# A second expert layer routed batch by batch inside the attention ahead of it

**Profiler page.** The page is one execution under the profiler, slowest core; times in us unless marked ns, Lnnn a source line. Parts: engine busy times, 40 slices in busy tenths (PEclk is TensorE's granted clock), DMA queues, the critical chain, the costliest instruction groups (busy, mean ns, idle before and its releaser), DMA issues. The chain is left out here.

```text
span 3274.2 us, 75243 instructions
## 1 busy us (share of the span) xinstructions
PE 2920.0 (89%) x32152; PEld 1862.0 (57%) x32152; DVE 1661.4 (51%) x3756; ACT 1152.2 (35%) x1955; POOL 422.3 (13%) x269
## 2 busy tenths in 40 slices
PE   5999899899988629997999999999999999999548
PEld 3766767676767527775444454444544454445536
DVE  3656666665656412222566545655466545654401
ACT  2332323232322101101455534554355534553111
POOL 1232222222222241111000000000000000000041
PEclk9999999999999659998999999999999999999569
DMA  5233232323232522213000001000100000000523
GB/s 168 47 53 51 51 58 44 56 46 59 43 59 40 183 90 77 85 48 111 2 1 1 1 1 39 1 1 1 39 1 1 1 1 26 1 1 10 188 71 108
DMA packets 371966, 152.61 MB, mean 47 GB/s; under 512 B 285018, under 2 KB 359749, under 8 KB 371633
## 3 DMA queue, kind: packets, MB, share of 16 engines
q1 hardware_dynamic: 344882, 103.12, 14.2%
q10 hardware_dynamic: 20992, 33.56, 3.0%
q0 software_dynamic: 5760, 11.12, 1.0%
HBM read 88.04 MB, written 63.67 MB: 46 GB/s over the span
## 5 line engine op out<-in xcount | busy, mean ns | idle before, releaser
L1198 ACT ACTIVATE at_E<-at_ring,at_ntop 128x1024 f32<-128x1024 f32 x512 | 570.2, 1114 | 726.4 <-DVE at_ntop L1261 726.4
L1261 DVE TENSOR_REDUCE at_ntop<-at_ring 128x1 f32<-128x1024 f32 x512 | 602.9, 1219 | 238.5 <-PE at_ring L1368 238.5
L1368 PE MATMUL at_ring<-at_Q,at_K 64*128 64x512 f32 x2048 | 510.3, 617 | 5.0 <-ACT at_E L1198 2.6
L1398 PE MATMUL at_mix<-at_E,at_Vs 128*64 128x512 f32 x2048 | 495.9, 605 | 0.1
L1368 PEld LDWEIGHTS at_ring<-at_Q,at_K 64*128 64x128 f32 x2048 | 176.7, 186 | 333.2 <-issue 148.8
L1398 PEld LDWEIGHTS at_mix<-at_E,at_Vs 128*64 128x64 f32 x2048 | 124.1, 136 | 184.0 <-issue 156.8
L458 DVE TENSOR_TENSOR dl_part<-dl_TB,dl_blk 128x1 f32<-128x1 f32 (+14 forms) x480 | 148.9, 310 | 133.6 <-DMA dl_blk<-dl_g_blocks 123.5
L1040 PE MATMUL m_bank<-m_w,m_hid 128*128 128x256 f32 (+1 forms) x896 | 198.4, 380 | 0.7 <-DVE m_hid L950 0.7
L1268 DVE RECIPROCAL at_rsum<-at_esum 128x2 f32<-128x2 f32 x256 | 42.1, 165 | 301.4 <-ACT at_E L1198 301.4
L355 ACT ACTIVATE dl_sq<-dl_low 128x1024 f32<-128x1024 f32 x32 | 32.7, 1023 | 422.4 <-PE dl_low L544 422.4
L1022 PE MATMUL m_bank<-m_rowsT,m_w 128*128 128x320 f32 (+1 forms) x768 | 179.6, 395 | 0.9 <-DVE m_rowsT L935 0.9
(11 more groups left out here) (169 smaller groups left out, 4036.3 us busy)
## 6 DMA issues: line engine op xcount, KB each, us to landing
dl_g_blocks<-dl_G SPq DMA_DIRECT2D x64, 256.0 KB, 4.0
m_w<-L_ffn_W ACTq DMA_DIRECT2D x16, 1024.0 KB, 7.7
m_w<-L_ffn_w ACTq DMA_DIRECT2D x16, 1024.0 KB, 7.9
dl_t_blocks<-dl_TB SPq DMA_DIRECT2D x32, 256.0 KB, 2.5
m_x_all<-x SPq DMA_DIRECT2D x16, 512.0 KB, 8.3
slots<-dl_empty SPq DMA_DIRECT2D x25, 260.0 KB, 9.7
m_rows<-slots SPq DMA_DIRECT2D x8, 650.0 KB, 4.2
dl_x_ln<-L_attn_x SPq DMA_DIRECT2D x64, 64.0 KB, 3.8
```

Source lines behind the costliest of these rows:

```text
L1198: act.activation(E[:, i], ring[(2 * g + h) % 3][:].rearrange("p i s -> p (i s)"), ACT.Exp, bias=ntop[:, i:i + 1], accum_out=esum[:, i:i + ...
L1261: dve.tensor_reduce(ntop[:, i:i + 1], ring[(2 * g + h) % 3][:].rearrange("p i s -> p (i s)"), AX.X, ALU.max, negate=True).then_inc(ntop_ok, 1)
L1368: last = pe.matmul(ring[(2 * g + h) % 3][:, q], K[HEAD[h], n % 2, t * P:(t + 1) * P], Q[HEAD[h], n % 2, q * 512:(q + 1) * 512], start=True ...
L1398: last = pe.matmul(mix[HEAD[h], q], Vs[:, i], E[:, i, q * 512:(q + 1) * 512], start=(t == 0), stop=(t == TB - 1))
```

**Timings so far.**

| what | value |
| --- | --- |
| time, median of 3 runs | 3269.46 us (3265.29 to 3274.08) |
| profiled execution | 3275.95 us, span 3274.2 us |
| TensorE matmul busy | 2920.0 us, 89% of the span |
| VectorE busy | 1661.4 us, 51% |
| ScalarE busy | 1152.2 us, 35% |
| GpSimd busy | 422.3 us, 13% |
| mean granted TensorE clock | 0.943 of full speed |

**Computes.**

```python
# attention, softmax over the queries (axis 2 of bhqk)
q = einsum('bsd,hpd->bhsp', x, q_w) + q_b      # k, v alike
scores = einsum('bhqp,bhkp->bhqk', q, k) / sqrt(64)
attn = softmax(scores, axis=2)
ctx = einsum('bhqk,bhkp->bqhp', attn, v)
out = concat(ctx) @ l_w.T + l_b
# experts: the first 160 tokens, in order, that choose an expert get a slot
logits = tokens @ gate_w + gate_b
idx, p = argmax(softmax(logits)), max(softmax(logits))
pos = cumsum(one_hot(idx), axis=0) at idx - 1;  keep = pos < 160
h = gelu(dispatch(tokens) @ w1[e] + b1[e])
expert_out = h @ w2[e] + b2[e]
out = keep * p * expert_out, back at each token's place
```

**Modification.** Attention now also routes the second expert layer. A batch's rows stay in a buffer of two batches, with room for their statistics, weight and number; during the next batch's pairs they are normalised, turned, multiplied with the gate and counted, with running counts carried from batch to batch, and scattered. The last batch is routed behind the last step in two groups of four tiles. Attention's result goes straight to the output tensor. Buffers are shared between the two layers: the weights of the first experts are loaded over the projection weights and turned inputs during the last pair, and the first experts' rows over Q. The expert stage that follows has no routing and one more clearing of semaphores stands at the end.

```diff
+class Handover:
+    def __init__(self, nc, ctx, name, cap, slots):
+        def sb(n, shape, dt=F32):
+            return ctx.enter_context(nc.sbuf_tensor(f"{name}_{n}", shape, dt))
+        self.nrow = cap // P if cap % P == 0 else 2
+        self.rp = cap // self.nrow
+        self.cst = sb("cst", [P, C_ALL])
+        self.w1 = sb("w1", [P, 3, KD, F])
+        self.w2 = [sb(f"w2_{u}", [P, F // P * D]) for u in range(2)]
+        self.b1 = sb("b1", [P, E_N, F // P])
+        self.rows = sb("rows", [P, 2 * S])
+        self.slots_t = slots.rearrange("(e j p) d -> e p j d", j=self.nrow, p=self.rp)
+        self.w_in = [nc.alloc_semaphore(name=f"{name}_w_in{u}") for u in range(3)]
+        self.rows_in = [nc.alloc_semaphore(name=f"{name}_rows_in{u}") for u in range(RB)]
+        self.held = self.w_in + self.rows_in
+    def rows_of(self, e):
+        n = self.nrow * ROW
+        return self.rows[0:self.rp, e % RB * n:(e % RB + 1) * n].rearrange("p (j d) -> p j d", d=ROW)
...
+def experts(nc, name, W1, b1, W2, b2, cap, out, hand):
+    nrow, rp = hand.nrow, hand.rp
...
+            sp.dma_start(w2[2], W2[2].rearrange("(f p) d -> p f d", p=P)).then_inc(hand.w_in[2], 16)
+            sp.dma_start(b2_sb[:], b2.unsqueeze(0)).then_inc(b2_in, 16)
+            for e in range(RB, E_N):
+                sp.wait_ge(placed[e % RB], 16 * nrow * (e // RB))
+                sp.dma_start(hand.rows_of(e), hand.slots_t[e]).then_inc(hand.rows_in[e % RB], 16)
...
+    M_STATS, M_NORM, M_TURN, M_ROUTE = 1, 2, 3, 5
+    NX, M_COLS = 4, 512 - 2 * TB * E_N
+    FAR = float(2 * E_N * cap)
+    GROUPS = [(b, 0, TB) for b in range(B - 1)] + [(B - 1, 0, TB // 2), (B - 1, TB // 2, TB // 2)]
...
+        ident, tri, one = (hand.cst[:, c:c + P] for c in (C_ID, C_TRI, C_ONE))
+        ranks = hand.cst[:, C_RANK:C_RANK + E_N]
+        wq, wk, wv = (hand.w1[:, u] for u in range(3))
...
+        row = sb("row", [P, 2, TB, ROW])
...
+        xT = [w[:].rearrange("p (k s) -> p k s", k=KD) for w in hand.w2]
+        Q = hand.rows[:].rearrange("p (u s) -> p u s", u=2)
...
+        def routing(g):
+            n, t = g // TB, g % TB
+            b, a = n // HP - 1, n % HP
+            if b < 0:
+                return None, None, None
+            turned = (b, t) if a == M_TURN else None
+            logits = None
+            if a == M_TURN and t > 0:
+                logits = (b, t - 1)
+            if a == M_TURN + 1 and t == 0:
+                logits = (b, TB - 1)
+            return turned, logits, b if a == M_ROUTE and t == 3 else None
...
+            sp.dma_start(wr[:], Wr.rearrange("(k p) n -> p k n", p=P)).then_inc(gate_in, 16)
+            sp.dma_start(bias_r[:], br.unsqueeze(0).broadcast_to([P, E_N])).then_inc(gate_in, 16)
+            sp.dma_start(hand.b1[:], b1.rearrange("e (f p) -> p e f", p=P),
+                         allow_slow_non_contiguous=True).then_inc(gate_in, 16)
             for b in range(B):
-                if b > 0:
-                    sp.wait_ge(stored, 16 * b)
-                sp.dma_start(x_res[:], x_t[b]).then_inc(r_in, 16)
+                if b >= 2:
+                    sp.wait_ge(stored, 16 * (b - 1))
+                    sp.wait_ge(sent, 16 * TB * (b - 1))
+                sp.dma_start(row[:, b % 2, :, 0:D], x_t[b]).then_inc(r_in, 16)
                 if b + 1 < B:
                     sp.wait_ge(xn_ok, TB * (b + 1))
                     sp.dma_start(x_ln[:], x_t[b + 1]).then_inc(x_in, 16)
+                else:
+                    sp.wait_ge(qk_ps, TB * NP)
+                    sp.wait_ge(v_ps, TB * NP)
+                    for u in range(3):
+                        sp.dma_start(hand.w1[:, u], W1[u].rearrange("(k p) f -> p k f", p=P)).then_inc(hand.w_in[u], 16)
+                        if u < 2:
+                            sp.dma_start(hand.w2[u][:].rearrange("p (f d) -> p f d", d=D),
+                                         W2[u].rearrange("(f p) d -> p f d", p=P)).then_inc(hand.w_in[u], 16)
                 sp.wait_ge(y_ok, TB * (b + 1) if b + 1 < B else TB * (B + 1))
-                sp.dma_start(out_t[b], x_res[:]).then_inc(stored, 16)
+                sp.dma_start(out_t[b], row[:, b % 2, :, 0:D]).then_inc(stored, 16)
+            sp.wait_ge(sent, 16 * NT)
+            for e in range(3):
+                sp.dma_start(hand.rows_of(e), hand.slots_t[e]).then_inc(hand.rows_in[e], 16)
             sp.wait_ge(stored, 16 * B)
+            sp.wait_ge(gate_in, 48)
...
+            def send(q):
+                b, first, n = GROUPS[q]
+                pool.wait_ge(numbered, b + 1)
+                pool.wait_ge(slot_ok, q + 1)
+                for t in range(first, first + n):
+                    at = b * TB + t
+                    pool.indirect_dma_start(
+                        out=slots, out_offset=bass.IndirectOffsetOnAxis(ap=slot_in[:, at:at + 1], axis=0),
+                        in_=row[:, b % 2, t], in_offset=None, bounds_check=E_N * cap - 1,
+                        oob_is_err=False).then_inc(sent, 16)
             for b in range(B):
                 pool.wait_ge(r_in, 16 * (b + 1))
-                pool.tensor_tensor(x_res[:], x_res[:], b_o[:].unsqueeze(1).broadcast_to([P, TB, D]),
-                                   ALU.add).then_inc(res_ok, 1)
+                pool.tensor_tensor(row[:, b % 2, :, 0:D], row[:, b % 2, :, 0:D],
+                                   b_o[:].unsqueeze(1).broadcast_to([P, TB, D]), ALU.add).then_inc(res_ok, 1)
+                pool.iota(row[:, b % 2, :, D + 3].bitcast(I32), pattern=[[P, TB]], base=b * S,
+                          channel_multiplier=1).then_inc(numbered, 1)
+                if b > 0:
+                    send(b - 1)
+            send(B - 1)
+            send(B)
...
+            def m_root(q, first, n):
+                b = GROUPS[q][0]
+                act.wait_ge(m_moments, TB * b + first + n)
+                act.activation(m_std[:, first:first + n], row[:, b % 2, first:first + n, D + 1], ACT.Sqrt,
+                               bias=eps[:, 0:1]).then_inc(m_std_ok, 1)
+            def keep_m_turned(b, j, ps):
+                at = TB * b + j
+                act.wait_ge(mt_ps, at + 1)
+                since(act, lg_ps, at - NX + 1)
+                act.activation(m_xT[:, at % NX], ps.rearrange("p (k t) -> p k t", k=KD), ACT.Copy).then_inc(mt_ok, 1)
+            def m_exponentials(q):
+                n = GROUPS[q][2]
+                act.wait_ge(shift_ok, q + 1)
+                act.activation(ex[:, 0:n], shifted[:, 0:n], ACT.Exp).then_inc(ex_ok, 1)
...
+                if b > 0 and a == M_NORM and t == 0:
+                    m_root(b - 1, 0, TB)
+                if b > 0 and a == M_ROUTE and t == 1:
+                    m_exponentials(b - 1)
                 if t == TB - 1:
                     keep_context(n)
+            for q in (B - 1, B):
+                _, first, n = GROUPS[q]
+                m_root(q, first, n)
+                if q == B:
+                    m_exponentials(B - 1)
+                for j in range(first, first + n):
+                    keep_m_turned(B - 1, j, bank[j][:, D:2 * D])
+            m_exponentials(B)
...
+            def m_statistics(b, j):
+                dve.wait_ge(y_ok, TB * (b + 1) if b + 1 < B else TB * B + j + 1)
+                dve.bn_stats(m_bn[:, j], row[:, b % 2, j, 0:D]).then_inc(m_stats, 1)
+                dve.wait_ge(m_stats, TB * b + j + 1)
+                dve.bn_aggr(row[:, b % 2, j, D:D + 2], m_bn[:, j]).then_inc(m_moments, 1)
+            def m_inverse_root(q, first, n):
+                b = GROUPS[q][0]
+                dve.wait_ge(m_std_ok, q + 1)
+                dve.reciprocal(row[:, b % 2, first:first + n, D + 1], m_std[:, first:first + n]).then_inc(m_rstd_ok, 1)
+                dve.wait_ge(m_rstd_ok, q + 1)
+            def m_normalise(b, j):
+                dve.wait_ge(xT_ps, TB * min(b + 2, B))
+                here = row[:, b % 2, j]
+                dve.tensor_scalar(xn[:, j], here[:, 0:D], here[:, D:D + 1], here[:, D + 1:D + 2],
+                                  ALU.subtract, ALU.mult).then_inc(xm_ok, 1)
+            def keep_logits(b, first, n, ps):
+                dve.wait_ge(lg_ps, TB * b + first + n)
+                dve.tensor_tensor(logit[:, first:first + n] if n == 1 else logit[:, 0:n],
+                                  ps.rearrange("p (t e) -> p t e", e=E_N),
+                                  bias_r[:].unsqueeze(1).broadcast_to([P, n, E_N]), ALU.add).then_inc(lg_ok, 1)
+            links = [0]
+            def step(ins):
+                links[0] += 1
+                ins.then_inc(chain, 1)
+                dve.wait_ge(chain, links[0])
+            def over_experts(v, n):
+                return v[:, 0:n].unsqueeze(2).broadcast_to([P, n, E_N])
+            def shift(q, logits_done):
+                n = GROUPS[q][2]
+                dve.wait_ge(lg_ok, logits_done)
+                step(dve.tensor_reduce(top[:, 0:n], logit[:, 0:n], AX.X, ALU.max))
```

(209 more changed lines are left out.)

144 lines of the change are left out of this document (132 added, 12 removed).

**After the run.** Change in run time: -2.7%.

The kernel after takes 3180.82 us (median of 4 runs, 3177.12 to 3185.05) against 3271.74 us before (4 runs): a ratio of 0.9732, 95% interval 0.9720 to 0.9745. That is 90.9 us less. The profiled executions have spans of 3181.5 and 3274.2 us, 92.7 us apart, and these two spans can be cut at the same events: ScalarE's copy of a pair's finished context (`at_CT`), and the first product of the second layer's first expert. First the copies of the kernel before, as the timeline of ScalarE has them (start us, us, engine, line, what): that of the first pair, those of pairs 11 to 14, counted from 1, in the second batch, and that of the last pair.

What follows compares the result with a forecast made beforehand. The prediction took TensorE to bound attention, with nothing running at pace behind it. Its terms summed as 3269 - 98 + 21 = 3192 us; it predicted 3191 us, 3174 to 3214 us eight times in ten.

Steps and rivals of the forecast that it cites:

- attention is paced by TensorE: Inside attention, TensorE was said to set the pace, busy 1097.98 of 1100 us, with VectorE at 632 and ScalarE at 545.
- the tail has hardly any useful work in it: Between attention's last products and the first expert product, 133 us were said to pass with hardly any useful work.
- The tail: From the end of attention to the first expert product: estimated at 35 us after the change, about 98 us less.
- The price on TensorE: Added TensorE work under attention: 48 transposes 9 us, 48 small logit products about 5 us, six count products 2 us.
- 4 us for table loads and VectorE's chains of small steps in the softmax loop: Under attention, table loads and VectorE's chains of small steps were said to delay the softmax by some 4 us.
- 1 to 2 us for one more clearing of semaphores: At the kernel's end, one more clearing of semaphores was said to cost 1 to 2 us.
- Net payback: Costs set against the tail's gain: TensorE's added products, softmax delays and one more semaphore clearing, 21 us together.
- The way to the other side: In the softmax loop, some 110 routing steps each losing 1 us of TensorE's time: 3300 us; slower by over 0.3%: 0.03.

**Why the prediction was right, and which of its terms were not.**

The main cause of the 90.9 us: behind attention's last step, 24 of 32 tiles no longer have to be turned, multiplied with the gate, chosen for and scattered before the first expert can start. From the last context copy to the first expert product the kernel before took 137.1 us and the kernel after 36.9. With only 8 of the 32 tiles routed in the old place, and all else as before, this stretch fell to 65.0 us and the kernel to 3198.75 us, so 72 of the 100 us go with the 24 tiles; some 6.6 of the 72 can be put down to weight loads, which held ScalarE's queue for 7.3 us instead of 13.9 in that kernel. The other 28 us are the way between the layers: no store, clearing and reload ahead of the first turning (18.9 us), between there and the last scatter no weight issues in ScalarE's queue and the work in two halves (7.8 us together), and 1.3 us at the end.

Point by point:

- That attention is paced by TensorE and that the tail has hardly any useful work in it: right. With TensorE's share of the routing left out under attention, its pairs went back from 46.21 and 42.97 us to 42.32 each; what VectorE, ScalarE and GpSimd still did for the routing (statistics, roots, normalising, choice, scatters) did not show.
- The tail, forecast at 35 us with 98 us gone: right within 3 us. The forecast counted from the end of attention's last products; from there (3024.88 before, 3035.21 after) 132.3 us became 32.1. From the start of the last context copy 137.1 became 36.9. Either way 100.2 us are gone.
- The price on TensorE, forecast as 9 us of transposes, 5 of logits and 2 of counts: the sum of 16 is near the measured 14.8, but by luck, since two terms were wrong in opposite directions. The logits were taken as 48 records of 27.4/128 us each at half clock. But a product on 32-bit data leaves two records here (128 for the 64 products of before, 96 for the 48 that were moved), where a transpose leaves one, so the same division gives 10 us and not 5; they cost 8.2. The transposes were put at their busy time of 9 us and cost 5.5, and the counts cost 1.2. Busy times of neighbouring groups overlap on TensorE itself: in the pair with turning and logits its groups add up to 52.7 us within 46.21 us. Under attention transposes, logits and counts are 23.6 us of busy time and lengthened it by 14.8; in a step with both, two transposes are busy for 0.38 us, but the group behind them starts 0.22 us after they do.
- 4 us for table loads and VectorE's chains of small steps in the softmax loop: nothing was measured. The pairs with the extra square root, with normalising and with statistics alone took no longer, and the pairs with the choice and counting cost 0.39 us each, which went away with TensorE's counts. VectorE rose from 632 to 652 of 1100 us, which its idle time took up.
- 1 to 2 us for one more clearing of semaphores: not seen. From the first expert product to the end took 2.8 us less, 1.0 in the products and the rest behind them.
- Net payback was therefore forecast at 21 us and came to 12.5 in attention, of which 14.8 were TensorE's products and -2.3 a gain that nothing aimed at, told of below. With the two terms above that cost nothing, this is most of why the kernel came out 10 us faster than the forecast of 3191 us.
- The way to the other side, 1 us lost in each of some 110 steps: the dearest steps, with turning and logits, cost about half a microsecond (0.57 us), the others close to none.
- The new place and time of the first weights, which the prediction did not price: worth nothing. Loaded at the start of the tail instead of during the last pair, they left the tail at 36.89 us.

**What to carry to other kernels.**

Routing, counting and scattering between two layers are worth moving under a stage that is full on another engine, as long as that engine's own share of the moved work is small: here 14.8 us were paid for some 65 to 72. Read the price from the length of a step with the work against one without it, or from one start to the next, not from busy sums, and check how many records one product leaves before dividing by them. What remains behind the stage should be cut by the amount of work that has to wait (here the last batch), since there one small step waits for another engine's: of the 36.9 us left here, TensorE was idle from 3054 to 3060 while VectorE and then GpSimd finished the last four tiles.

**What was not expected of the hardware.**

One fixed piece of GpSimd's work delays attention or not by where in a step it falls. In the kernel before, GpSimd's addition of the output bias to a batch of rows started at 1983.06 and took 4.52 us. VectorE's two scalings of the values, on chip memory only, usually take 0.42 us together; here, in VectorE's timeline, they took 2.64 and ended 0.2 us after GpSimd did, while the addition that reads its input from the accumulators ran through at 0.28. Not all work on chip memory was held: the reciprocal between them took its usual 0.17.

```profile
1983.26 0.28 DVE L1255 TENSOR_TENSOR at_V<-at_ring,at_b_v 128x128 f32<-128x128 f32 x1
1984.95 0.17 DVE L1268 RECIPROCAL at_rsum<-at_esum 128x2 f32<-128x2 f32 x1 [1.40 <-ACT at_E L1198]
1985.15 2.64 DVE L1272 TENSOR_SCALAR at_Vs<-at_V,at_rsum 128x64 f32<-128x64 f32 x2
```

In the kernel after, the same addition ran from 1978.95 to 1983.49 and held the scalings up for only 0.3 us (0.74 us for the two, from 1982.97 on). The pairs in which these additions fell took 43.76, 43.41 and 43.35 us before and 42.74, 42.74 and 42.75 after: 2.3 us less in all, which no part of the change aimed at. It is not noise: the two other kernels with the old residual buffer took 43.1 to 43.5 us in these pairs, the two others with the new one 42.74 or 42.75. In the new one a batch's rows no longer wait for the store of the batch before, so the addition starts earlier in its step. The Trainium skill, in "SBUF — State Buffer", section "SBUF: two separate sides", states that VectorE and GpSimd share a port pair as an exclusive lock, held for a whole instruction, and that only some of VectorE's instructions ask for it. By that rule a scaling waits for GpSimd's end and a read from the accumulators need not; the trace agrees, with 2.64 us against 0.28.
